# GpSimd scales the rounded up tile back from the powers, VectorE the gate tile

## The edit

VectorE multiplies only the gate half of `w_q`, by a `w_back` of half the width, which ScalarE spreads from half of the powers. GpSimd multiplies the up half itself, straight from the powers with a broadcast over 32 columns; in its order this stands ahead of the next tile of `w_y`. The transpose waits for both halves.

```diff
-            ("w_back", [P, 2, 2 * D], BF16))
+            ("w_back", [P, 2, D], BF16))
...
-            sp.wait_ge(S["wgrid_scaled"], j + 1)
+            sp.wait_ge(S["wgate_scaled"], j + 1)
+            sp.wait_ge(S["wup_scaled"], j + 1)
...
+                def scaled_back_up(j):
+
+                    pool.wait_ge(S["wclip_ready"], j + 1)
+                    if j >= 2:
+
+                        until_turned(pool, j - 2)
+                    pool.tensor_tensor(in_blocks(w_q[:, j % 2, 1]), in_blocks(w_grid[:, j % 2, 1]),
+                                       spread(w_pow[:, j % SCALES, DB:2 * DB], DB), ALU.mult).then_inc(S["wup_scaled"], 1)
...
                 for j in range(STEPS):
+                    scaled_back_up(j)
                     if j + 2 < STEPS:
                         scaled_rows(j + 2)
                     attend(j)
...
-                    dve.tensor_tensor(flat(w_q[:, j % 2]), grid, w_back[:, j % 2],
-                                      ALU.mult).then_inc(S["wgrid_scaled"], 1)
+                    dve.tensor_tensor(w_q[:, j % 2, 0], w_grid[:, j % 2, 0], w_back[:, j % 2],
+                                      ALU.mult).then_inc(S["wgate_scaled"], 1)
...
-                    act.copy(in_blocks(w_back[:, j % 2]), spread(w_pow[:, j % SCALES], NB)).then_inc(S["wback_ready"], 1)
+                    act.copy(in_blocks(w_back[:, j % 2]), spread(w_pow[:, j % SCALES, 0:DB], DB)).then_inc(S["wback_ready"], 1)
```

More of the change, by code:

```diff
@@ L303, in decoder_layer @@
             "xn1_ready", "x1_ready", "xn2_ready",
-            "w_chain", "wr_ready", "wy_ready", "wabs_ready", "wclip_ready", "wback_ready", "wgrid_scaled", "w_turned0", "w_turned1",
+            "w_chain", "wr_ready", "wy_ready", "wabs_ready", "wclip_ready", "wback_ready", "wgate_scaled", "wup_scaled", "w_turned0", "w_turned1",
             "dr_ready", "dy_ready", "dabs_ready", "dclip_ready", "dq_ready", "d_turned0", "d_turned1",
@@ L963, in spread_powers @@
                     if j >= 2:
-                        act.wait_ge(S["wgrid_scaled"], j - 1)
-                    act.copy(in_blocks(w_back[:, j % 2]), spread(w_pow[:, j % SCALES], NB)).then_inc(S["wback_ready"], 1)
+                        act.wait_ge(S["wgate_scaled"], j - 1)
+                    act.copy(in_blocks(w_back[:, j % 2]), spread(w_pow[:, j % SCALES, 0:DB], DB)).then_inc(S["wback_ready"], 1)
                 def take_xt1(t):
@@ L1358, in _ @@
                     if 0 < j < STEPS - 1:
-                        pe.wait_ge(S["wgrid_scaled"], j)
+                        pe.wait_ge(S["wgate_scaled"], j)
                     if j in BUSY_AT:
```

## What the kernel has to compute

```python
def _quantize_mx(x, ebits, mfrac, emax_elem, max_norm):
    xb = x.reshape(shp[:-1] + (shp[-1] // BLOCK, BLOCK))        # BLOCK = 32
    amax = jnp.max(jnp.abs(xb), axis=-1, keepdims=True)
    sexp = jnp.floor(jnp.log2(jnp.where(amax == 0, 1.0, amax))) - emax_elem
    scale = jnp.exp2(sexp)
    q = _quantize_elem(xb / scale, ebits, mfrac, max_norm) * scale
    return q.reshape(shp)
...
gate = _mx_linear(x, w_gate)      # w_gate, w_up: 2048 x 512, float32
up = _mx_linear(x, w_up)
inter = jax.nn.silu(gate) * up
return _mx_linear(inter, w_down)
```

## The kernel as it stood

| | before |
|---|---|
| median of 3 runs | 268.53 us (266.81 to 269.13) |
| the profiled execution, and its slowest core's span | 267.87 us, 266.1 us |
| VectorE (DVE) busy | 230.8 us (87%) |
| TensorE (PE) busy | 210.9 us (79%) |
| ScalarE (ACT) busy | 140.2 us (53%) |
| GpSimd (POOL) busy | 126.7 us (48%) |
| VectorE busy between 27 and 50 us | 22.45 of 23.00 us |
| VectorE busy between 79 and 102 us | 22.06 of 23.00 us |

### One profiled run, no edit

One profiled execution on the slowest core, in us unless ns is written; L12 is line 12 of the kernel. 1 busy time (PEld: TensorE's weight loads), 2 busy tenths in 40 slices (PEclk: granted clock), 3 DMA queues, 4 the chain that ended last, 5 costly groups with the idle time before them and its releaser, 6 DMA issues.

```text
span 266.1 us, 4722 instructions; the slowest of 8 cores (261.6 to 266.1 us)
## 1 busy us (share of the span) xinstructions
PE 210.9 (79%) x1592; PEld 117.5 (44%) x1592; DVE 230.8 (87%) x479; ACT 140.2 (53%) x319; POOL 126.7 (48%) x120
## 2 busy tenths in 40 slices
PE   0157749894897889879889897998898979697964
PEld 0034526453364754544645644454444434243431
DVE  3699999999799988899999898788995999999671
ACT  1467539473576645666676576676532234334330
POOL 4532353527253331333553334454453688888650
PEclk9999995597579999999999799999999999999987
DMA  7999729294559244573333332201110000001003
GB/s 148 298 311 288 175 47 208 62 185 122 137 104 214 41 79 23 116 224 79 77 63 84 73 84 63 59 20 22 21 22 20 0 0 2 18 21 25 20 0 79
DMA packets 41240, 24.17 MB, mean 91 GB/s; under 512 B 26624, under 2 KB 34816, under 8 KB 41216
## 3 DMA queue, kind: packets, MB, share of 16 engines
q1 hardware_dynamic: 41136, 23.73, 39.5%
q10 hardware_dynamic: 80, 0.13, 0.1%
HBM read 16.52 MB, written 1.05 MB: 66 GB/s over the span
## 4 chain that ended last, share of the span: by engine, by line
DVE 42%; PE 20%; issue 13%; POOL 11%; DMA 6%; ACT 5%; SPq 1%; POOLq 1%; DVEq 0%; ACTq 0%
DVE nmx L722 6%; POOL w_y L534 5%; PE psum L1223 4%; PE psum L1280 4%; PE psum L1241 3%; DVE top L779 3%; DVE pt L734 3%; DVE w_grid L866 3%; DMA w_gu<-w_q 3%; DMA x_in<-in_x_dram 3%; DVE w_y L853 3%; DVE w_q L878 3%; POOL iq L575 2%; DVE stats L407 2%; DVE inter L806 2%
## 5 line engine op out<-in xcount | busy, mean ns | idle before, releaser
L534 POOL TENSOR_TENSOR w_y<-w_raw,w_r 128x1024 f32<-128x1024 f32 x16 | 30.6, 1914 | 29.5 <-DVE w_r L647 29.5
L1022 ACT ACTIVATE p<-psum,nmx 128x512 f32<-128x512 f32 (+3 forms) x64 | 33.2, 525 | 18.1 <-DVE nmx L722 17.9
L565 POOL TENSOR_TENSOR d_q<-d_grid,d_pow 128x512 bf16<-128x512 bf16 x16 | 16.8, 1049 | 52.2 <-DVE d_grid L714 52.2
L957 ACT ACTIVATE w_abs<-w_y 128x1024 bf16<-128x1024 f32 x16 | 16.9, 1056 | 31.6 <-POOL w_y L534 31.5
L722 DVE TENSOR_REDUCE nmx<-psum 128x2 f32<-128x1024 f32 (+3 forms) x32 | 26.1, 818 | 7.0 <-PE psum L1227 6.8
L1302 PE MATMUL psum<-w_gu,xq_t 128*128 128x512 bf16 x128 | 30.1, 379 | 0.8 <-ACT xq_t L1055 0.8
L1241 PE MATMUL psum<-ident,p 128*128 128x128 f32 x160 | 24.2, 284 | 7.8 <-DVE pt L734 7.8
L1204 PE MATMUL psum<-w_abs,ident_b 128*128 128x512 bf16 x32 | 13.4, 512 | 21.3 <-ACT w_abs L957 21.3
L1223 PE MATMUL psum<-k_sb,q_sb 32*128 32x512 f32 (+3 forms) x128 | 26.2, 485 | 0.3 <-DVE w_grid L866 0.3
L637 DVE TENSOR_REDUCE w_top<-w_raw 128x32 f32<-128x1024 f32 x16 | 19.4, 1213 | 5.6 <-DMA w_raw<-in_w_up_dram 5.6
L1241 PEld LDWEIGHTS psum<-ident,p 128*128 128x128 f32 x160 | 18.5, 144 | 12.4 <-DVE pt L734 10.0
(11 more groups left out here) (101 smaller groups left out, 485.0 us busy)
## 6 DMA issues: line engine op xcount, KB each, us to landing
w_raw<-in_w_gate_dram SPq DMA_DIRECT2D x16, 256.0 KB, 3.7
w_raw<-in_w_up_dram SPq DMA_DIRECT2D x16, 256.0 KB, 4.5
d_raw<-in_w_down_dram SPq DMA_DIRECT2D x16, 256.0 KB, 3.8
x_in<-in_x_dram SPq DMA_DIRECT2D x4, 256.0 KB, 8.3
wq_sb<-in_wq_t_dram SPq DMA_DIRECT2D x1, 1024.0 KB, 12.4
wo_sb<-in_wo_t_dram SPq DMA_DIRECT2D x1, 1024.0 KB, 7.8
out_dram<-x_res SPq DMA_DIRECT2D x7, 128.0 KB, 2.3
wkv_sb<-in_wkv_t_dram SPq DMA_DIRECT2D x1, 512.0 KB, 10.1
```

The source lines that it names most:

```text
L534: pool.tensor_tensor(in_blocks(flat(w_y[:, j % 2])), in_blocks(flat(w_raw[:, j % RAW])), spread(w_r[:, j % SCALES], NB), ALU.mult).then_in ...
L1022: ins = act.activation(p2[:, (4 * u + hh) % P2_RING, 0:m], where(label)[:, hh % 2, 0:m], ACT.Exp, bias=nmx2[:, u, hh:hh + 1], accum_out=su ...
```

## On the chip

The kernel now needs 1.5% more time.

The kernel became slower: 272.68 us against 268.83 us (medians of four executions each), a ratio of 1.015 (95% interval 1.0081 to 1.022). In some executions, of either kernel, TensorE's granted clock is lower on the cores of a die and the time is some per cent longer; these are left out of every ratio here, and since the profiled execution of the change (277.89 us) is one of them, its rows are taken from core 3, on the die whose clock (0.954) is that of before (0.952).

The account below looks back on a forecast made before the run. VectorE's instructions were taken to bound the quantising stage, DMA its start. Ten steps at 0.3 us gave 3.0 us, less 2.1 and 0.2, so about 0.7 us gained: 268.0 us predicted, range 265.8 to 270.6 us.

Parts of the forecast that it names:

- in plain steps this fits its idle time: Quantising steps without an add or norm statistics: GpSimd's new multiply, about 1.05 us, fits where GpSimd idles, costing nothing.
- The gain of a step: Quantising stage: halving the width of VectorE's scaling frees about 0.3 us a step, counted for ten steps as 3.0 us.
- The adds: Steps where GpSimd adds to x_in: w_y comes 1.05 us later behind the multiply; two of four adds cost that each.
- The start: First two quantising steps: DMA sets the pace, so they give nothing, and a later up half costs some 0.2 us.
- The far side: All four adds cost 1.05 us, GpSimd slowed beside VectorE, TensorE's clock lowered longer: about 272 us; slower by over 1%: chance 0.17.

## Afterwards

### Why the prediction was wrong

The prediction was 268.0 us, within 265.8 to 270.6 us: ten steps with 0.3 us gained, less 2.1 us at two adds to `x_in` and 0.2 us at the start, 0.7 us in all (from 268.53 us this sum gives 267.8 us). The kernel took 272.68 us, 1.5% more than before.

**The step that failed: "in plain steps this fits its idle time".** The prediction put the cost of GpSimd's new multiply at nothing in plain steps, those without an add or statistics of a norm, because GpSimd idles there. GpSimd had the time, but VectorE could not work on undisturbed beside it. While the multiply ran, VectorE's `w_r` (the inverses of the powers, 128x32 integers) could not finish: it took 1.02 us instead of 0.17, and ended 0.03 us after the multiply. A plain step grew from 4.79 to 5.38 us instead of shrinking to 4.5. Such a hold, of a VectorE instruction until GpSimd's instruction beside it has ended, is the main cause of the loss; a smaller share is the multiply's place in GpSimd's order. The traces add it up between VectorE's scalings of step 2 and of step 15, the last (for the change on the cores 0 to 3, whose die has the granted clock of before):

| mean of a core, us | before, 8 cores | the change, cores 0 to 3 |
|---|---|---|
| the stretch | 75.2 | 80.2 |
| of it, held: `w_r`, `w_pow`, the clip, `d_r`, `d_pow` beyond their usual 0.17 or 0.43 us | 1.0 | 8.2 |
| VectorE's sums waiting for TensorE | 1.4 | 2.4 |
| VectorE's scaling waiting for a transpose | 0.2 | 1.0 |
| `nmx` in the last step waiting for TensorE | 0.6 | 0.0 |

The holds cost 7.2 us, the waits 1.2 us net, and 13 narrower scalings gave back 3.5 us at 0.27 us each. That makes 4.9 us, and the stretch is 5.0 us longer.

The runs agree. With `w_r` alone moved to a place where GpSimd idles, the ratio fell from 1.015 to 1.0073, half of the loss, while the same move in the kernel before gave 0.9995. With `w_pow` (the powers, 128x32) moved as well, which by then was held by GpSimd's `w_y`, it was 1.0052, and the plain step 4.61 us. Each of these ratios overlaps with the next in its interval, and the first and the last only touch, so the shares are shown by the step (5.38, 4.87, 4.61 us) and not by the time.

The Trainium skill, SBUF — State Buffer, section "SBUF: two separate sides", describes a pair of SBUF ports that VectorE and GpSimd share as an exclusive lock, kept by whoever starts first for its whole instruction, against VectorE's instructions in a 2-port mode, or with two inputs in SBUF where GpSimd's instruction reads SBUF. The traces agree: `w_r` and `w_pow` end 0.03 to 0.04 us after GpSimd's instruction, and GpSimd's multiply takes 1.28 us instead of 1.05 where it starts beside VectorE's `w_q`. That these integer instructions run in a 2-port mode was not measured by itself.

**The gain of a step was right.** 0.3 us a step were forecast; with GpSimd's multiply left out a plain step took 4.52 us, 0.27 us less, and the kernel 0.9885 of before.

**The adds** were to cost 2.1 us, by `w_y` coming later at two of the four. The path was right, the size was not: in the change VectorE's sums wait 1.0 us more than before, and its scaling 0.8 us more for transposes, which the prediction did not count there. With the holds in plain steps out of the way, making `w_y` ahead of the multiply brought the ratio from 1.0052 down to 0.9977, about 2.0 us. That this is nearly the forecast 2.1 us is luck: about a third of what VectorE saved by it lies at the sums, the rest at transposes and in the last step.

**The start** was to give nothing and cost 0.2 us. The scaling of step 2 began at 27.2 us before and 28.3 us in the change (median over cores). `w_r` is held there too, but the microsecond can't be put down to it: with `w_r` moved in the kernel before it began at 28.1 us as well, and that kernel lost no time.

**The far side** was named at about 272 us: all four adds, GpSimd slowed beside VectorE, and TensorE's clock lowered for longer. That the kernel came out near this is luck. GpSimd was slowed by 0.23 us in a plain step, but the chain of waits there runs through VectorE alone; the waits at the sums grew by 1.0 us and not by four times 1.05; and the granted clock was 0.954 on the cores 0 to 3, against 0.952 before. It was VectorE that was held, and that was no part of the forecast.

What stays open: with `w_pow` and `w_r` moved and `w_y` ahead of the multiply the kernel is at 0.9977, still 0.9 points or some 2.5 us from the kernel without the multiply. The traces place 1.4 us of it ahead of the last scaling (101.5 against 100.1 us): a plain step is 0.09 us longer there (4.61 against 4.52), and a step with an add mostly 7.16 us against 6.51, since `w_pow` is held in three or four of them, mostly 0.71 us instead of 0.17. Where the rest arises was not separated. Nor was it settled why the kernel lost about 4 us where the stage lost over 5.

### What to carry to other kernels

Idle time of GpSimd is not free to fill when VectorE bounds the kernel: ask which of VectorE's instructions will run at that moment, and look in the trace, the one of before included, for small ones that grow to the length of GpSimd's. Place those where GpSimd waits, or the moved work beside instructions that don't mind, here reductions and sums from PSUM, 1.21 us with or without GpSimd beside them. And put work that nobody waits for behind the tile that the next engine needs: the same multiply behind `w_y` instead of ahead of it was worth 2.0 us.

### What the runs showed of the hardware

The length of a hold is set by what is left of the holder, not by the held instruction: one of 0.17 us took 1.02 us beside a multiply of 1.28, and 0.64, 0.92 or 1.48 us where the rest of a `w_y` of 1.91 us was still to run. In these rows the held instruction of 0.17 us ended 0.03 to 0.04 us after the holder, a held clip of 0.43 us 0.28 us after it. The other way round GpSimd's instruction grew by a little less than the overlap: 0.23 us where 0.37 us of VectorE's `w_q` were left, and 0.44 us where 0.58 us were left. Busy time counts the hold as work, so VectorE looked as full as before (22.66 against 22.06 of 23 us); only the duration of one instruction against its usual one shows it.
